# Two accumulation homes and one 1 MB accumulating transfer per pair of states in a macaron FFN / selective-scan kernel

**Profiler page.** One profiled execution on the slowest core, in us unless ns is written; L12 is line 12 of the kernel. 1 busy time (PEld: TensorE's weight loads), 2 busy tenths in 40 slices (PEclk: granted clock), 3 DMA queues, 4 the chain that ended last, 5 costly groups with the idle time before them and its releaser, 6 DMA issues.

```text
span 877.3 us, 13894 instructions
## 1 busy us (share of the span) xinstructions
PE 661.1 (75%) x4896; PEld 545.5 (62%) x4896; DVE 691.4 (79%) x1087; ACT 543.5 (62%) x1151; POOL 681.8 (78%) x531
## 2 busy tenths in 40 slices
PE   4576695559978898779869896979788994247468
PEld 4455484347857686668758674868576873136357
DVE  4984599578978799669967997879877996799821
ACT  5421676756696569746894679566965687256232
POOL 0282398889899899969997999798997989689212
PEclk9987896669998999789969998899978996759869
DMA  9300259955886487675777588558756666776400
GB/s 359 112 1 1 97 108 205 193 109 123 184 181 138 97 183 171 135 153 130 161 169 154 128 177 193 121 113 187 162 123 140 151 146 155 176 154 141 90 1 25
DMA packets 42550, 121.60 MB, mean 139 GB/s; under 512 B 5872, under 2 KB 14832, under 8 KB 42480
## 3 DMA queue, kind: packets, MB, share of 16 engines
q0 software_dynamic: 19008, 69.21, 41.7%
q1 hardware_dynamic: 23472, 51.49, 18.6%
HBM read 47.03 MB, written 4.46 MB: 59 GB/s over the span
## 4 chain that ended last, share of the span: by engine, by line
DVE 30%; PE 18%; POOL 16%; ACT 14%; issue 13%; DMA 8%; DVEq 0%; POOLq 0%; ACTq 0%
DVE states L868 16%; PE work L394 14%; POOL shared L1066 8%; DMA shared<-shared 7%; DVE shared L890 5%; PE stat L394 4%; POOL hid_lo L1052 4%; ACT decay L692 2%; DVE q L927 2%; DVE q L923 2%; POOL square L288 2%; POOL shared L1077 1%; ACT sp_e L668 1%; DVE hid L834 1%; ACT square L613 1%
## 5 line engine op out<-in xcount | busy, mean ns | idle before, releaser
L394 PE MATMUL work<-x_hi,q 128*128 128x256 f16 x1408 | 336.0, 286 | 45.9 <-issue 18.3
L1066 POOL TENSOR_TENSOR shared<-shared,b_row 128x1024 f32<-128x1024 f32 x128 | 339.7, 2655 | 9.6 <-DVE states L868 6.9
L394 PE MATMUL work<-x_lo,q 128*128 128x256 f16 x1408 | 335.1, 285 | 0.0
L868 DVE TENSOR_TENSOR_SCAN states<-decay,last_state,shared 128x256 f32<-128x256 f32 x448 | 302.6, 738 | 11.3 <-ACT decay L692 5.7
L692 ACT ACTIVATE decay<-shared,a_neg 128x256 f32<-128x256 f32 x512 | 219.8, 467 | 72.4 <-DVE states L868 69.2
L1052 POOL TENSOR_TENSOR hid_lo<-hid,hid_hi 128x256 f16<-128x256 f32 x176 | 143.5, 927 | 81.0 <-ACT hid_hi L643 81.0
L394 PEld LDWEIGHTS work<-x_hi,q 128*128 128x128 f16 x1408 | 145.0, 103 | 72.9 <-issue 37.5
L394 PE MATMUL work<-hid_hi,q 128*128 128x256 f16 x704 | 172.1, 290 | 20.0 <-POOL hid_lo L1052 18.4
L890 DVE TENSOR_TENSOR shared<-states,c_row 128x1024 f32<-128x1024 f32 x128 | 155.8, 1217 | 34.0 <-DMA shared<-shared 27.9
L394 PE MATMUL work<-hid_lo,q 128*128 128x256 f16 x704 | 171.6, 289 | 0.0
L394 PEld LDWEIGHTS work<-x_lo,q 128*128 128x128 f16 x1408 | 144.3, 102 | 25.0 <-issue 1.0
(11 more groups left out here) (105 smaller groups left out, 737.2 us busy)
## 6 DMA issues: line engine op xcount, KB each, us to landing
shared<-shared POOLq DMA_DIRECT2D x125, 512.0 KB, 5.5
b_row<-bc_dram SPq DMA_DIRECT2D x32, 512.0 KB, 4.5
c_row<-bc_dram SPq DMA_DIRECT2D x32, 512.0 KB, 5.4
x_in<-xT SPq DMA_DIRECT2D x8, 512.0 KB, 5.6
shared<-x POOLq DMA_DIRECT2D x7, 512.0 KB, 10.0
outT<-shared SPq DMA_DIRECT2D x7, 512.0 KB, 3.2
shared<-w1T SPq DMA_DIRECT2D x4, 704.0 KB, 8.4
shared<-w2T SPq DMA_DIRECT2D x4, 704.0 KB, 12.4
```

Source lines behind the costliest of these rows:

```text
L394: return nc.tensor.matmul(out, lhsT, rhs, start=start, stop=stop)
L868: nc.vector.tensor_tensor_scan(out=states[:, k, :], data0=decay[pair][:, k % 2, :], data1=dbx[:, g % DBX_RING, k, :], initial=state, op0=A ...
L1066: nc.gpsimd.tensor_tensor(dbx[:, g % DBX_RING, :, :], u[:, par, :, :], bcast(b_row[:, group % 2, n % ROWS, :]), ALU.mult).then_inc(dbx_don ...
```

**Timings so far.**

| what | before |
|---|---|
| time, median of 3 | 877.09 us |
| profiled execution: time, span | 879.1 us, 877.3 us |
| busy: DVE, POOL, PE, ACT | 691.4, 681.8, 661.1, 543.5 us |
| accumulating transfers | 125 + 7 of 512 KB, median 5.5 and 10.0 us from issue to landing |
| bytes moved by DMA | 121.60 MB |
| TensorE clock granted, mean | 0.87 |

**Task.**

```python
def _quantize(w):
    gamma = jnp.mean(jnp.abs(w))
    return jnp.clip(jnp.round(w / (gamma + EPS)), -1.0, 1.0)

def ffn(x, w1, w2, w3):
    return (sigmoid(x @ Q(w1).T) * (x @ Q(w2).T)) @ Q(w3).T

def attn(x, W_x, W_dt, b_dt, A_log, D_param):
    xz = x @ W_x.T                       # 128 of dt_raw, 16 of B, 16 of C
    dt = softplus(dt_raw @ W_dt.T + b_dt)
    a = -exp(A_log)
    # per token t, per state n:  h[n] = exp(dt*a[n]) * h[n] + dt*B[n]*x
    # y = sum over n of h[n] * C[n]
    return y + x * D_param

x = x + 0.5 * ffn(layernorm(x), w1, w2, w3)
x = x + attn(layernorm(x), ...)
x = x + 0.5 * ffn(layernorm(x), w1, w2, w3)
```

**Modification.** The sum of a chunk lies in two homes, `x2(c)` and `y(c)`, which now stand in one tile, so that one transfer of 1 MB adds two products (an even and an odd state) to both. `x2` starts as the output of FFN1 (there is no `x1` tile and no transfer of it any more), and `y` starts as `D * xln`, written by ACT. `y` has two buffers, `prod` has two pairs. The means of LN0 and LN2 in the loop come from four matmuls each on the unfolded tile; POOL no longer folds their input, but folds the squares of LN0, whose variance then takes one matmul per half. In the first stage ACT makes the sign of `w + threshold` for part of w2 and all of w3, and DVE combines it by one `is_gt, min`; POOL quantises nothing; DVE makes the first `relu`; LN0 of chunk 1 and three up-projections of its FFN1 come earlier. All four order tables are new; `ffn_down` is placed per output tile, the softplus tail per step.

```diff
-DBX_RING, PROD_RING, X_RING = 3, 3, 3
+DBX_RING, PAIR_RING, X_RING, Y_RING = 3, 2, 3, 2
...
 AT_POOL = dict(
-    lo1=[2, 2, 12, 12, 21, 21, 30, 31, 32, 40, 40], lo2=[81, 81, 91, 102, 110, 111, 121, 121, 130, 132, 140],
-    fold_x2=20, fold_sq2=31, x_lo2=51, softplus=132, fold_x0=92, x_lo0=152, add_x1=112, add_odds=10)
+    add_y=40, fold_sq0=132, fold_sq2=60, lo1=[22, 30, 40, 40, 50, 50, 50, 50, 50, 50, 50],
+    lo2=[110, 112, 121, 130, 131, 132, 132, 140, 140, 140, 140], softplus=[131, 131, 132, 140], x_lo0=152,
+    x_lo2=72)
 AT_ACT = dict(
-    gate2=[60, 70, 71, 80, 81, 90, 92, 101, 111, 120, 120],
...
+    gate2=[81, 82, 91, 102, 112, 120, 120, 121, 130, 131, 132], ...
 AT_DVE = dict(
-    ... centre2=23, recip2=43, norm2=51, ...
+    ... centre2=43, recip2=62, norm2=70, ...
...
-            def add_prod(c, n):
-                prod_n = prod[:, prod_use(c, n) % PROD_RING, :, :]
-                if n % 2 == 0:
-                    wait_x1_added(pool, c)
-                    if n > 0:
-                        pool.wait_ge(even_added, 16 * evens_before(c, n))
-                    pool.wait_ge(prod_done, NS * c + n + 1)
-                    nc.gpsimd.dma_start(x2[:, c % X_RING, :, :], prod_n, accum_op=ALU.add).then_inc(even_added, 16)
-                elif n > 1:
...
-            def add_odds(c): ...
-            def add_x1(c): ...
+            def add_pair(c, pair):
+                if pair == 0:
+                    pool.wait_ge(down_read, 2 * ffn1_pass(c) + 2)
+                    pool.wait_ge(d_xln_done, c + 1)
+                else:
+                    pool.wait_ge(pair_added[c % 2], pairs_added(c, pair))
+                pool.wait_ge(prod_done, NS * c + 2 * pair + 2)
+                nc.gpsimd.dma_start(x2_and_y(c), prod_pair(PAIRS * c + pair), accum_op=ALU.add).then_inc(pair_added[c % 2], 16)
+
+            def add_y(c):
+                pool.wait_ge(pair_added[c % 2], pairs_added(c, PAIRS))
+                nc.gpsimd.dma_start(x2(c), y(c), accum_op=ALU.add).then_inc(y_added, 16)
...
                     if s == 0 and not first(c):
-                        add_prod(c - 1, NS - 1)
-                    elif s > 0 and not (last(c) and s == NS - 1):
-                        add_prod(c, s - 1)
+                        add_pair(c - 1, PAIRS - 1)
+                    elif s > 0 and s % 2 == 0:
+                        add_pair(c, s // 2 - 1)
...
             # PE, in the loop
-                        ln_mean_of(2, c, None)
+                        pe.wait_ge(y_added, 16 * c)
+                        ln_mean_of(2, c, x2(c - 1))
...
-                        ln_mean_of(0, c + 3, None)
+                        pe.wait_ge(x_loaded[c % 2], 16 * (c // 2 + 2))
+                        ln_mean_of(0, c + 3, x_in[:, c % 2, :, :])
                     if now == AT_PE["var0"]:
-                        ln_var_of(0, c + 3)
+                        ln_var_of(0, c + 3, True)
...
             # DVE, before writing a product
+                if g // 2 >= PAIR_RING:
+                    before = g // 2 - PAIR_RING
+                    dve.wait_ge(pair_added[before // PAIRS % 2], pairs_added(before // PAIRS, before % PAIRS + 1))
...
             # first stage
+            def sign(m, lo, hi, n):
+                q, w = weights(m, lo, hi)
+                nc.scalar.activation(q, w, ACT.Sign, bias=thr[:, m, 0:1]).then_inc(sign_ready, 1)
...
+            def quantise_signed(m, nth, lo, hi):
+                nc.vector.scalar_tensor_tensor(out=q, in0=w, scalar=thr[:, m, 0:1], in1=q,
+                                               op0=ALU.is_gt, op1=ALU.min).then_inc(quantised, 1)
```

More of the change, by code:

```diff
@@ L96, in macaron @@
         dbx = carve(DBX_RING)
[L97 to L98 removed]
+        prod = carve(2 * PAIR_RING)
         dt = carve(2)
         u = carve(2)
[L101 to L102 removed]
+        sums = carve(X_RING + Y_RING)
         last_state = sb("last_state", [P, NS, KD])
@@ L213, in bank_of, with x2, y, x2_and_y @@
             return work[(which + item) % 3]
[L215 to L239, removed]
+        PAIRS = NS // 2
+        def x2(c):
+            return sums[:, c % X_RING, :, :]
+        def y(c):
+            return sums[:, X_RING + c % Y_RING, :, :]
+        def x2_and_y(c):
+            i, j = c % X_RING, X_RING + c % Y_RING
+            return sums[:, i:j + 1:j - i, :, :]
+        def pairs_added(c, n):
+            return 16 * (PAIRS * (c // 2) + n)
+        def prod_pair(pair):
+            i = 2 * (pair % PAIR_RING)
+            return prod[:, i:i + 2, :, :]
+        def prod_of(c, n):
+            return prod[:, 2 * ((NS * c + n) // 2 % PAIR_RING) + n % 2, :, :]
         def which_before(f, which):
@@ L250, in macaron @@
         W_CUTS = [0, 2, 5, 8, KH]
+        W2_READY = [2, 4, 5, 6]
+        BY_SIGN = 2
+        UP_EARLY = 3
         W_DVE = [(0, 1), (0, 3)]
@@ L272, in bcast, with softplus_step @@
             return row.unsqueeze(1).to_broadcast([P, KD, TC])
[L274 to L284, removed]
+        def softplus_step(waits, engine, c, par, h):
+            if h == 0:
+                waits.wait_ge(sp_w, c + 1)
+                engine.tensor_tensor(sp_t[:, :, :], sp_e[:, :, :], sp_t[:, :, :], ALU.subtract).then_inc(sp_tail, 1)
+            elif h == 1:
+                waits.wait_ge(sp_tail, 3 * c + 1)
+                waits.wait_ge(sp_ln, c + 1)
+                engine.tensor_tensor(sp_t[:, :, :], sp_l[:, :, :], sp_t[:, :, :], ALU.add).then_inc(sp_tail, 1)
+            elif h == 2:
+                waits.wait_ge(sp_tail, 3 * c + 2)
+                engine.tensor_tensor(dt[:, par, :, :], dt[:, par, :, :], sp_t[:, :, :], ALU.add).then_inc(sp_tail, 1)
+            else:
+                waits.wait_ge(sp_tail, 3 * c + 3)
+                engine.tensor_tensor(u[:, par, :, :], dt[:, par, :, :], xln[:, :, :], ALU.mult).then_inc(u_done, 1)
         def fold(waits, engine, summed, count, dst, src):
@@ L383, in _ @@
                 two = slice(2 * pair, 2 * pair + 2)
-                nc.sync.dma_start(out_v[:, two, tokens(NC - 1)], x2[:, out_ring, two, :]).then_inc(x2_stored[out_ring], 16)
+                nc.sync.dma_start(out_v[:, two, tokens(NC - 1)], x2(NC - 1)[:, two, :]).then_inc(x2_stored[out_ring], 16)
             for ring in range(X_RING):
@@ L394, in mm, with ln_mean_of @@
                 return nc.tensor.matmul(out, lhsT, rhs, start=start, stop=stop)
-            def ln_mean_of(i, count, src, bank=stat):
+            def ln_mean_of(i, count, src, bank=stat, folds=1):
                 if src is None:
-                    pe.wait_ge(fold_x[i], 2 * count)
+                    pe.wait_ge(fold_x[i], 2 * folds)
                 n = KD if src is not None else 1
@@ L442, in ffn_up, with ffn_down @@
                 ins.then_inc(up_done, 1)
[L444 to L461, removed]
+            def ffn_down(f, which, m):
+                bank = bank_of(which, KH + m // 2)
+                if m % 2 == 0:
+                    pe.wait_ge(hid_done, KH * f + KH - 2 + m // 2)
+                n = 0
+                for h in range(KH):
+                    if m == 0 and h >= KH - 4:
+                        pe.wait_ge(hi_done, KH * f + h + 1)
+                        pe.wait_ge(lo_done, KH * f + h + 1)
+                    elif m == 0 and h == 0:
+                        pe.wait_ge(hi_done, KH * f + KH - 4)
+                        pe.wait_ge(lo_done, KH * f + KH - 4)
+                    for part in (hid_hi, hid_lo):
+                        ins = mm(bank[:, m % 2, :], q3[:, h, m * P:(m + 1) * P], part[:, h, :], n == 0, n == 2 * KH - 1)
+                        n += 1
+                if m % 2 == 1:
+                    ins.then_inc(down_done, 1)
             def project_dt_raw(c):
@@ L513, in _ @@
                 ffn_up(0, 0, h)
+            pe.wait_ge(hid_done, KH)
+            ln_mean_of(0, 2, None, ln0_bank, 2)
             pe.wait_ge(quantised, 10)
[L515 to L519, removed]
+            for m in range(2):
+                ffn_down(0, 0, m)
+            ln_var_of(0, 2, True, ln0_bank)
+            for m in range(2, KD):
+                ffn_down(0, 0, m)
+            ln_spread_of(0, 2, ln0_bank)
             pe.wait_ge(ln_out[0], 1)
-            ln_mean_of(1, 1, None)
-            ln_var_of(1, 1, True)
+            pe.wait_ge(down_read, 2)
+            ln_mean_of(1, 1, x2(0))
+            ln_var_of(1, 1)
             ln_spread_of(1, 1)
+            pe.wait_ge(ln_hi[0], 2)
+            pe.wait_ge(ln_lo[0], 2)
+            ffn_up(1, 0, 0)
             pe.wait_ge(params_loaded, 16 * 6)
             project_dt_raw(0)
[L526 to L531, removed]
+            project_dt(0, 0, decay[0])
+            project_dt(0, 1, decay[1])
+            project_bc(0, stat)
+            for h in range(1, UP_EARLY):
+                ffn_up(1, 0, h)
             def beside_scan(c, now):
@@ L575, in beside_scan @@
                     for h in due(AT_PE["up1"], now):
+                        if first(c) and h < UP_EARLY:
```

(122 more changed lines are left out.)

104 lines of the change are left out of this document (44 added, 60 removed).

**After the run.** The kernel now needs 3.6% less time.

The changed kernel takes 844.89 us (median of four runs, 839.86 to 851.17 us) against 876.04 us; the ratio is 0.964 with a 95% interval of 0.959 to 0.969. The profiled execution took 851.17 us with a span of 849.4 us, so the profile shows the slowest of the four and 27.9 us less span than the profile of before.

A forecast was written before the change was run, and what follows sets the result against it. POOL, the fullest engine, was taken to bound the loop before, and DVE's 79.5 us per chunk plus remaining waits after. Loop, chunk 0, first stage and end gave 877 - 27 - 2 - 4 + 2 = 846 us, range 828 to 869.

The forecast's parts named there:

- An issue of 1 MB costs no more than one of 512 KB: POOL's transfer issues in the loop: eight of 17 per chunk go, saving 9.5 us if the larger issue costs no more.
- POOL gets 12.7 us less per chunk: POOL in the loop: eight issues (9.5 us) and two input folds (5.2 us) go, one fold of squares (2.0 us) comes.
- VectorE's waits of 27.9 us for a product buffer mostly go with the pairs: VectorE in the loop: 27.9 us of waits mostly go, a pair's buffer being wanted again only about 17 us later.
- The waits for decays, 15.1 us, stay: VectorE in the loop: its 15.1 us of waits for decays were claimed to remain after the change.
- Four to five us in each of six middle chunks, 27 us: Six middle chunks, 93.3 us each before: each gets 4 to 5 us shorter, 27 us in all.
- Chunk 0 gives 2 us: Chunk 0, where POOL is full too: 2 us less.
- The end costs 2 us more: End of the kernel: the last pair lands later than a single product did, 2 us more.
- The first stage gives 4 us: Before the first scan at 106.4 us: ACT takes part of DVE's quantising, LN0 of chunk 1 is reordered; 4 us less.
- The way to the other side: Loop: serial 1 MB transfers fall behind, FFN2 spills into the next chunk, 3 us more per chunk, 895 us; slower 0.08.

**Why the prediction was right, and which of its steps were not.**

The forecast was 846 us and the kernel took 844.9, against 876.0 before. The main cause is the one it named: GpSimd (POOL) was the fullest engine of the loop (84.7 us of work in a chunk of 93.3; TensorE 78.6, VectorE 78.4), and the change takes work off it (78.1 us in 89.4). With nothing but 63 idle additions (81.7 us) put back on POOL, which brings its work per chunk to 85.6 us, the changed kernel took 869.1 us, 24.3 of the 31 us that had been gained. With single transfers per product given back it took 861.4 us, with the folds of two LayerNorm inputs given back 864.7 us. In the changed kernel POOL waits 72.5 us for the scans of VectorE (6.9 before): it is no longer always behind. What holds the loop now is not one engine: VectorE works 78.2 us per chunk and TensorE 77.7, and on the chain of waits through the six middle chunks the accumulating transfers hold 18.3% of the time, 7.8% before.

Point by point:

- "An issue of 1 MB costs no more than one of 512 KB": right, 1.16 us against 1.13 to 1.17.
- "POOL gets 12.7 us less per chunk": mis-sized, 6.7 (84.7 to 78.1). The step took the listed times at face value: eight issues of 1.19 us, 9.5 us, and two folds, 5.2 us. Given back one at a time, the single transfers added 4.5 us per chunk to POOL's busy time (over the run 0.57 us for each issue, listed at 1.02) and the two folds 3.6. The listed times of neighbours overlap, and each grows with what stands beside it; columns start and length, kernel before:

```profile
296.58 2.35 POOL L1066 TENSOR_TENSOR shared<-shared,b_row 128x1024 f32<-128x1024 f32 x1
...
308.25 2.61 POOL L1066 TENSOR_TENSOR shared<-shared,b_row 128x1024 f32<-128x1024 f32 x1
310.54 1.16 POOL L1082 DMA_DIRECT2D shared<-shared  x1
311.15 2.94 POOL L1066 TENSOR_TENSOR shared<-shared,b_row 128x1024 f32<-128x1024 f32 x1
```

The issue starts 0.3 us before the product ahead of it ends, and the product behind starts 0.5 us before the issue ends, but both products are longer than one without an issue beside it (2.35 us). So a listed time is not what an operation costs here: all of POOL's groups in the kernel before add up to 803 us, and POOL was busy 681.8 us.
- "VectorE's waits of 27.9 us for a product buffer mostly go with the pairs": they went (2.0 us left), but the step misread them and their worth. They were waits for the single sum buffer `y` at state 1 of each chunk: a fourth product buffer in the kernel before left them at 27.7 us. And they cost nothing: with a second `y` in the kernel before they were all gone and the time was 874.4 us, ratio 0.998 (0.996 to 1.000). "The waits for decays, 15.1 us, stay": they fell to 4.6.
- "Four to five us in each of six middle chunks, 27 us": 23.2 us, 3.9 each. The period fell less than POOL's work did (6.7 us). VectorE and TensorE, busy 78.2 and 77.7 us per chunk, were by then as full as POOL, and POOL's idle time per chunk rose from 8.6 to 11.4 us.
- "Chunk 0 gives 2 us": it gave none (+0.9). "The end costs 2 us more": chunk 7 and the rest cost 3.4 more.
- "The first stage gives 4 us": mis-sized, 9.0. With the signs of the weights taken from ScalarE and the comparisons divided between VectorE and POOL again (one run), the first scan came at 103.7 us instead of 97.4. The step named the signs and the reordering but had no row for either, and missed what VectorE's comparisons cost while POOL compares beside them (4.65 and 4.89 us, against 0.75 and 1.02 alone).
- The way to the other side, serial 1 MB transfers falling behind, did not come as a loss: they land in 8.8 us in the median (6.6 to 13.2 over all accumulating transfers) and a pair of states takes 89.4 / 8 = 11.2 us. Yet part of it is there: POOL waits 13.5 us in all for the transfer before, and the share of the transfers in the chain of waits more than doubled.

That the total came so close is partly luck, because the errors cancel: by the profiles the loop gave 4 us less, chunk 0 and the end 4 less, the first stage 5 more, and the median run is 6 us faster than the one that was profiled.

What stays open: how much of the loop's gain is POOL's time alone. The medians give nearly all of it, but by the profiles the kernel with the idle additions has its six middle chunks at 550.2 us, 13.6 above the changed kernel and 9.6 below the kernel before, though POOL works as long as it did there. Open too is what each engine's new order is worth by itself. The changed mechanisms with the old tables took 919.2 us and the old mechanisms with the new tables 933.8, both slower than the kernel before, but in both some pieces had to be placed by hand, and in the first POOL waited for one of them (42.6 us for the squares of a LayerNorm). The runs show that the freed POOL is needed for the gain, not that it is enough under any order. The granted clock rose as well (0.87 to 0.904 in the profiles); no run isolates it. With the idle additions on POOL it was 0.884, between the two.

**What to carry to other kernels.**

Judge an engine by what it does when it is given time: if it starts to wait for the next engine in the chain, it had been behind. A pad of idle work on it, which no other engine waits for, measures what its time costs. A list of busy times overstates what taking an operation away will free (12.7 us expected here, 6.7 measured); the busy time of whole stretches, with and without it, tells. A wait of an engine that is not the limit can be removed whole and give nothing (28 us of waits, 1.5 us of time, within the noise). When work on an in-order engine is moved, its place has to be found again: after one such move in the kernel before, POOL waited 39 us more for a single input (55.0 against 16.0 us) and the kernel took 43 us more.

**What the runs showed of the hardware.**

The issue of an accumulating transfer on POOL is listed at the same time for 512 KB and 1 MB (1.13 to 1.17 us before, 1.16 after), and 63 issues more raised POOL's busy time by only 35.8 us, 0.57 us each. The landing grew from 5.5 to 8.8 us. The Trainium skill, page "DMA: Bandwidth & Descriptors", section "Anatomy of one DMA — SWDGE (gpsimd) path", says that many descriptors can be emitted before their generation costs more, and this trace agrees (1.16 us for 1 MB, 1.13 to 1.17 for 512 KB). The same section of the Trainium skill gives a fit of 2.0 us plus bytes over 436 GB/s, by which an estimate is 3.2 and 4.4 us for the two sizes; here, adding into SBUF beside other transfers, it took 5.5 and 8.8, and the measurement decides.

VectorE's comparisons of w3 in the kernel before ran beside POOL's of the same weight. VectorE's, then POOL's (columns: minimum, median, maximum in ns, first and last start in us):

```profile
L923 DVE TENSOR_SCALAR q<-shared,thr x2: 4646/4770/4893, 44.1 to 50.9; 128x1024 f16<-128x1024 f32 x1, 128x1536 f16<-128x1536 f32 x1
```

```profile
L1106 POOL TENSOR_SCALAR q<-shared,thr x2: 4154/4156/4157, 44.0 to 50.8; 128x1536 f16<-128x1536 f32 x2
```

The same shapes without POOL beside them, in the changed kernel: 0.753 us for 128x1024 (4.646 before) and 1.015 us for 128x1536 (4.893 before). Both lost about 3.9 us. The Trainium skill, page "SBUF — State Buffer", section "SBUF: two separate sides", says that VectorE in a mode that uses two ports and GpSimd take one pair of ports in turn, each for a whole instruction; the trace agrees, since both comparisons start 0.1 us after one of POOL's of 4.15 us and end 0.6 and 0.8 us after it, nearly their own 0.75 and 1.02 us. Two comparisons had been given to POOL that take VectorE 1.0 us each alone, and cost it 3.9 us each. The signs on ScalarE took 1.56 us for 128x1536 in the changed kernel and slowed no comparison like this.
